# First attention: PSUM banks of a maximum pass released one by one, transposes issued a slot ahead of their readers, a memset behind the first normalisation

## The chip, the cores and the metric

The kernel runs on one core of one Trainium2 chip. The metric is the device time of one execution in microseconds (us), lower is better. A core has a matrix engine (TensorE, in the rows PE, with PEld for its weight loads), a vector engine (VectorE, DVE), a scalar engine (ScalarE, ACT), GpSimd (POOL), and queues of DMA transfers issued here by SyncE (SP). The engines work side by side, each through its own instructions in order, and wait for one another on semaphores. TensorE writes its results to PSUM, eight banks of 128 partitions by 512 fp32 numbers; DVE and ACT read them there.

## The reference, cut to what matters

Two transformer blocks on x (4 batches, 256 tokens, width 128) with a context of the same shape. Each block has a cross attention and a feed-forward part. The change lies in the first attention, with 16 heads of 8 numbers each:

```python
x = x + _L0_xattn_ref(_layernorm(x), ctx_1024, ctx_1024, ...)   # H = 16, D_K = 8
x = x + _L0_ffn_ref(_layernorm(x), ...)                          # gate, merged experts, gelu
x = x + _L1_xattn_ref(_layernorm(x), ctx_1024, ctx_1024, ...)    # H = 16, DK = 64, 128 memory keys
x = x + _L1_ffn_ref(_layernorm(x), ...)                          # router, top 2 of 8, conv
# _L0_xattn_ref: q, k, v = projections; then for each batch and head
scores = jnp.einsum('bhqd,bhkd->bhqk', q, k) / jnp.sqrt(jnp.float32(D_K))
stable = scores - jnp.max(scores, axis=-1, keepdims=True)
e = jnp.exp(stable)
attn = e / jnp.sum(e, axis=-1, keepdims=True)
ctx = jnp.einsum('bhqk,bhkd->bhqd', attn, v)   # then @ Wo.T + bo
```

## The kernel before

A function `schedule()` writes a list of units by hand. A unit is one piece of TensorE work with the PSUM banks that it fills and the engines that read them ("a" for ACT, "v" for DVE), or a step without a bank. Every engine walks the same list and does its own part, so the list is the order of all engines. When a unit fills a bank, TensorE first waits until the last reader of that bank is done; those waits are worked out from the list (`before`, lines 311 to 321). A wait blocks all that stands behind it on TensorE.

Banks come from a ring counter. `small` takes the next bank of a group, `double` takes two: it first rounds the counter up to an even number. In the first attention the units use banks 4 to 7 (`narrow0`), while banks 0 to 3 hold the scores.

The units of the first attention, for batch b:
- `xt0`: two transposes of the normalised rows `xn` (L541), copied to `xt` by ACT (L846). `k0`, `q0`: projections, two sets of four heads each; `q0` reads `xt`. ACT (L833), or DVE for batch 0 (L1212), moves them to SBUF.
- `a0` (b, u), u = 0 to 7: a first pass over the scores in bf16, for a pair of head groups, into two banks. DVE takes the row maximum of both banks in one `tensor_reduce` of 128x1024 numbers into `nm0` (L1222) and then adds one to `a0_read_v`. This is the maximum pass; there are 32 of them.
- `t0`: transposes of `nm0` (L575) after the passes of the batch (or of its first half, in batch 0); DVE adds them to `q0` (L1230), so that the scores come out with the maximum taken off.
- `s0` (b, u): the scores in fp32 into banks 0, 1 or 2, 3; ACT takes the exponential (L853). `o0`: the products with `v0`, copied by ACT (L860). `d0`, `w0`: sums and heads put together, DVE reciprocal (L1242), the output product and the residual (L1247).
- beside them, to fill TensorE: `v0` (L1204), `v1` (L1259), `k1` (L880) for the second attention, and `xt1`, `g1` (transposes and gate of the feed-forward part, ACT L846 and L867).

The attention runs in 16 slots (b, g), b = 0 to 3, g = 0 to 3. A slot has two or three `a0` passes of what is due next, two `s0` units, then the units of the table `dense[b, g]`, then `o0`. The table sets where `xt0`, `q0`, `xt1` and `g1` stand.

POOL clears buffers, takes the inverse root for the layer norm (L978, L979), and sets the whole of `v0` to one (L985) before DVE writes the values over the first columns of each head. That memset stands right behind the inverse root of batch 0, while DVE does `normalise(0, 0)` (L1101), which needs the same root.

## Time and profile before

| | |
|---|---|
| median of 3 runs | 408.55 us (404.74 to 410.23) |
| the profiled execution | 405.28 us; span from first to last instruction 403.5 us |
| mean granted TensorE clock | 0.935 of full speed |
| TensorE busy | 340.3 us (84%) |
| DVE busy | 235.6 us (58%) |
| ACT busy | 168.9 us (42%) |
| POOL busy | 140.3 us (35%) |
| chain that ended last | PE 62%, DVE 25%, issue 6%, POOL 3% |
| maximum passes (L1222) | 32 instructions, 38.0 us, mean 1221 ns |
| first attention | about 4.4 to 119 us of the span |

The busy share says that TensorE sets the pace, but not everywhere: the chain of work that ended last has a quarter of its length on DVE. How much a change is worth in the first attention is read from what TensorE waits for there, slot by slot, and from the granted clock of each stretch. The clock has two levels here, 1.00 (2.4 GHz) and 0.50 (1.2 GHz).

### The profile page before, as it was taken

Reading aid. Unit: us, or ns where it says so; the run is one execution under the profiler, and the core shown is the slowest. Engines: PE = TensorE matmul, PEld = TensorE weight load, DVE = VectorE, ACT = ScalarE, POOL = GpSimd, SP = SyncE. Lnnn points to the kernel's source line nnn. Section 1 sums busy time; section 2 is a strip of 40 time slices with the busy share of each in tenths; the row PEclk is TensorE's granted clock in tenths of the full one; section 3 lists DMA queues with packets and bytes.
Section 4 is the critical chain, followed back from the end, with each engine's and each line's share of the span. In section 5 each row is a group of like instructions: output and inputs, shape, how many; then the busy total and the mean of one; then the engine's idle time right before and its main releaser. Section 6 shows DMA issues by size and latency. Waiting matters only on the chain.

```text
span 403.5 us, 7191 instructions
## 1 busy us (share of the span) xinstructions
PE 340.3 (84%) x2740; PEld 221.6 (55%) x2740; DVE 235.6 (58%) x427; ACT 168.9 (42%) x279; POOL 140.3 (35%) x162
## 2 busy tenths in 40 slices
PE   4788888899988987787999899989999997985564
PEld 3465544455547874463666566655667553663543
DVE  5788675665444366967444344243442299798645
ACT  3235535535742437414556456525553442321001
POOL 6501000010101004100755556817575755623052
PEclk9969988989999999969999999999999997999675
DMA  5990000002010000010000050000400040000000
GB/s 176 415 397 4 2 2 2 0 2 54 16 38 2 0 2 2 2 36 18 0 2 2 1 108 2 2 2 3 106 2 1 3 107 1 8 7 14 15 0 13
DMA packets 7952, 15.79 MB, mean 39 GB/s; under 512 B 1648, under 2 KB 5872, under 8 KB 6896
## 3 DMA queue, kind: packets, MB, share of 16 engines
q1 hardware_dynamic: 7920, 15.34, 11.9%
q8 instruction: 23, 0.38, 0.4%
q14 instruction: 9, 0.07, 0.1%
HBM read 14.71 MB, written 0.57 MB: 38 GB/s over the span
## 4 chain that ended last, share of the span: by engine, by line
PE 62%; DVE 25%; issue 6%; POOL 3%; ACT 2%; DMA 1%; POOLq 0%; DVEq 0%; ACTq 0%
PE psum L519 60%; DVE nm L1222 4%; DVE neg_max L1308 3%; DVE rden L1333 3%; DVE xn L1101 2%; DVE rden L1242 1%; POOL rstd L979 1%; ACT r_p L853 1%; DVE stats L1089 1%; PE psum L541 1%; PE psum L771 1%; DVE r_q L1114 1%; POOL late_sb L1050 1%; POOL late_sb L1051 1%; DVE r_q L1128 1%
## 5 line engine op out<-in xcount | busy, mean ns | idle before, releaser
L1308 DVE TENSOR_REDUCE neg_max<-psum 128x2 f32<-128x768 f32 x64 | 60.3, 957 | 56.1 <-PE psum L519 56.1
L921 ACT ACTIVATE r_p<-psum 128x1536 f32<-128x1536 f32 x32 | 46.5, 1453 | 60.2 <-PE psum L519 60.2
L1050 POOL TENSOR_TENSOR late_sb<-r_p 128x512 f32<-128x512 f32 x32 | 41.4, 1294 | 56.2 <-ACT r_p L921 56.0
L519 PE MATMUL psum<-r_p,r_v 128*32 128x256 f32 (+1 forms) x512 | 52.2, 399 | 5.0 <-DVE r_ko L1334 5.0
L978 POOL TENSOR_SCALAR veps<-mv 128x2 f32<-128x2 f32 x16 | 4.8, 302 | 146.9 <-DVE mv L1092 146.7
L519 PE MATMUL psum<-r_q,r_ko 64*128 64x256 f32 x384 | 47.6, 381 | 0.0
L1051 POOL TENSOR_TENSOR late_sb<-late_sb,r_p 128x512 f32<-128x512 f32 x32 | 40.7, 1271 | 2.5
L1222 DVE TENSOR_REDUCE nm<-psum 128x4 f32<-128x1024 f32 x32 | 38.0, 1221 | 5.4 <-PE psum L519 5.0
L853 ACT ACTIVATE r_p<-psum 128x1024 f32<-128x1024 f32 x32 | 31.1, 1023 | 20.0 <-PE psum L519 20.0
L519 PEld LDWEIGHTS psum<-r_p,r_v 128*32 128x32 f32 (+1 forms) x512 | 23.0, 126 | 29.9 <-issue 14.5
L519 PEld LDWEIGHTS psum<-r_q,r_ko 64*128 64x128 f32 x384 | 35.0, 191 | 7.0 <-issue 0.3
L519 PE MATMUL psum<-r_ko 32*128 32x256 f32 (+1 forms) x384 | 28.1, 367 | 3.4 <-issue 1.7
L1006 POOL TENSOR_TENSOR x_sb<-x_sb,rows_sb 128x128 f32<-128x128 f32 x32 | 13.9, 454 | 46.9 <-DVE xn L1101 46.9
L519 PEld LDWEIGHTS psum<-r_ko 32*128 32x128 f32 (+1 forms) x384 | 18.4, 160 | 14.5 <-issue 8.8
L519 PE MATMUL psum<-r_ko,r_q 64*128 64x384 bf16 x128 | 21.4, 337 | 5.2 <-DVE neg_max L1308 4.9
L1259 DVE TENSOR_TENSOR r_v<-psum,rows_sb 128x512 f32<-128x512 f32 x16 | 11.0, 690 | 19.5 <-PE psum L519 19.5
L934 ACT ACTIVATE r_ko<-psum 128x512 f32<-128x512 f32 x24 | 14.4, 598 | 16.1 <-PE psum L519 16.1
L519 PE MATMUL psum<-late_sb,ones 128*64 128x256 f32 x128 | 19.8, 389 | 1.3 <-POOL late_sb L1051 1.3
L1333 DVE RECIPROCAL rden<-psum 128x256 f32<-128x256 f32 x8 | 14.0, 1755 | 10.6 <-PE psum L519 10.4
L519 PE MATMUL psum<-xt,r_w 128*64 128x256 f32 x128 | 19.3, 388 | 0.7 <-ACT xt L846 0.6
L833 ACT ACTIVATE r_ko<-psum,bias 128x256 f32<-128x256 f32 x28 | 11.8, 476 | 18.4 <-PE psum L519 18.4
L519 PE MATMUL psum<-ctx_sb,r_w 128*64 128x256 f32 (+1 forms) x96 | 19.3, 390 | 0.1
(135 smaller groups left out, 565.8 us busy)
## 6 DMA issues: line engine op xcount, KB each, us to landing
r_q<-in_tw SPq DMA_DIRECT2D x4, 1024.0 KB, 15.9
r_q<-inverse_rows SPq DMA_DIRECT2D x6, 512.0 KB, 5.7
late_sb<-in_late SPq DMA_DIRECT2D x1, 1484.0 KB, 10.1
r_ko<-in_mem_k SPq DMA_DIRECT2D x4, 256.0 KB, 3.8
rows_sb<-in_rows SPq DMA_DIRECT2D x1, 836.0 KB, 7.0
r_w<-in_wv SPq DMA_DIRECT2D x1, 512.0 KB, 10.9
r_w<-in_wk SPq DMA_DIRECT2D x1, 512.0 KB, 15.6
r_w<-in_wq SPq DMA_DIRECT2D x1, 512.0 KB, 19.6
```

The source lines that it names most:

```text
L519: return nc.tensor.matmul(o, w, m, start=start, stop=stop, skip_group_check=True)
L833: ins = nc.scalar.activation(to[:, b, g, :], bank(o, slice(j * S, (j + 1) * S)), ACT.Identity, bias=bias[:, g:g + 1])
L853: nc.scalar.activation(p0[:, n % 4].rearrange("p j k s -> p j (k s)"), psum[:, o:o + 2, :], ACT.Exp, scale=float(DK0) ** -0.5).then_inc(se ...
L921: nc.scalar.activation(p1[:, at:at + 2].rearrange("p n k s -> p n (k s)"), scores1, ACT.Exp, scale=float(DK1) ** -0.5).then_inc(sem("s1_re ...
L934: done(nc.scalar.activation(out_and_sums[:, 0:2 + b % 2:1 + b % 2, c, :], bank(o).rearrange("p (n s) -> p n s", n=2), ACT.Copy), kind)
L1006: ins = nc.gpsimd.tensor_tensor(xb[layer][:, t, :], xs[layer][:, t, :], row(key), ALU.add)
L1050: then(nc.gpsimd.tensor_tensor(to, p1[:, n:n + 2, 0, :], p1[:, n:n + 2, 1, :], ALU.add))
L1051: nc.gpsimd.tensor_tensor(to, to, p1[:, n:n + 2, 2, :], ALU.add).then_inc(sem("key_sum_ready"), 1)
L1222: signal(nc.vector.tensor_reduce(nm0[:, nm_buffer(b, 1 if b == 0 and u >= 4 else 0), :, at:at + ROWS0 + 1:ROWS0].rearrange("p t j -> p j t ...
L1259: signal(nc.vector.tensor_tensor(v1[:, t, cols], bank(o), row("bv1")[:, cols], ALU.add), kind)
L1308: signal(nc.vector.tensor_reduce(neg_max1[:, b % 2, qt, :, c], psum[:, o:o + 2, 0:keys], AX.X, ALU.max, negate=True), kind)
L1333: then(nc.vector.reciprocal(rd, bank(o, slice(S, 2 * S))))
```

## The change

Three things are edited.

1. The `a0` units take their banks with a new helper `two`, which doesn't round the counter up: their two banks are the next two of the ring, whatever they are (7 and 4, or 5 and 6, too). DVE takes the maximum of each bank with an instruction of its own (128x512 numbers), and each adds one to `a0_read_v`. A unit that reuses the first bank waits for the first of the two counts only. `a0` itself still waits for both of its banks before its first matmul, and `t0` for all the passes.
2. In the table, `xt0` of batches 2 and 3 moves from slot (b, 3) to the end of slot (b, 2), a slot ahead of the `q0` that reads it. `g1` of batch 1 moves from slot (2, 3) to the head of slot (3, 0), and `g1` of batch 2 from slot (3, 3) to behind the loop; `xt1` of batch 1 changes places with a `v1`.
3. POOL waits for `xn_ready` (the end of `normalise(0, 0)` on DVE) before the memset of `v0`.

```diff
+    def two(kind, key, readers, banks):
+
+        at = ring[0] % len(banks)
+        units.append((kind, key, (banks[at], banks[(at + 1) % len(banks)]), readers))
+        ring[0] += 2
+
...
-    double("a0", (0, 0), "v", everything)
+    two("a0", (0, 0), "v", everything)
...
-        (0, 2): [("k0", (2, 0), "a"), ("v0", (1,), "v"), ("norm", (0, 3), "")],
-        (0, 3): [("xt0", (2,), "a"), ("q0", (2, 0), "a"), ("t0", (1, 2), "v")],
+        (0, 2): [("k0", (2, 0), "a"), ("v0", (1,), "v"), ("xt0", (2,), "a"), ("norm", (0, 3), "")],
+        (0, 3): [("q0", (2, 0), "a"), ("t0", (1, 2), "v")],
...
-        (1, 2): [("k0", (3, 0), "a"), ("v1", (5, 0), "v"), ("norm", (1, 0), "")],
-        (1, 3): [("xt0", (3,), "a"), ("q0", (3, 0), "a"), ("xt1", (0,), "a"), ("t0", (2, 2), "v")],
+        (1, 2): [("k0", (3, 0), "a"), ("v1", (5, 0), "v"), ("xt0", (3,), "a"), ("norm", (1, 0), "")],
+        (1, 3): [("q0", (3, 0), "a"), ("xt1", (0,), "a"), ("t0", (2, 2), "v")],
...
-        (2, 3): [("xt1", (1,), "a"), ("v1", (7, 1), "v"), ("g1", (1,), "a"), ("t0", (3, 2), "v")],
-        (3, 0): [("k1", (0, 0), "a"), ("v1", (0, 0), "v")],
+        (2, 3): [("v1", (7, 1), "v"), ("xt1", (1,), "a"), ("t0", (3, 2), "v")],
+        (3, 0): [("g1", (1,), "a"), ("k1", (0, 0), "a"), ("v1", (0, 0), "v")],
...
-        (3, 3): [("xt1", (2,), "a"), ("k1", (0, 3), "a"), ("v1", (1, 1), "v"), ("g1", (2,), "a")],
+        (3, 3): [("xt1", (2,), "a"), ("k1", (0, 3), "a"), ("v1", (1, 1), "v")],
...
+    small("g1", (B - 2,), "a", wide)
     small("v1", (2, 0), "v", wide)
...
+        reads = len(banks) if kind == "a0" else 1
         for who in readers or "v":
-            read_count[kind, who] = read_count.get((kind, who), 0) + 1
+            read_count[kind, who] = read_count.get((kind, who), 0) + reads
             when_read[kind, key, who] = read_count[kind, who]
-        for k in banks:
-            last_of_bank[k] = [(f"{kind}_read_{who}", read_count[kind, who]) for who in readers or "v"]
+        for i, k in enumerate(banks):
+            later = reads - 1 - i if reads > 1 else 0
+            last_of_bank[k] = [(f"{kind}_read_{who}", read_count[kind, who] - later) for who in readers or "v"]
...
             pool.wait_ge(sem("rstd_ready"), 1)
+            pool.wait_ge(sem("xn_ready"), 1)
             nc.gpsimd.memset(v0[:, :, :, :].rearrange("p t h e -> p (t h e)"), 1.0).then_inc(sem("v0_ones"), 1)
...
-                    signal(nc.vector.tensor_reduce(
-                        nm0[:, nm_buffer(b, 1 if b == 0 and u >= 4 else 0), :, at:at + ROWS0 + 1:ROWS0].rearrange("p t j -> p j t"),
-                        psum[:, o:o + 2, :].rearrange("p j (t s) -> p j t s", t=TB), AX.X, ALU.max, negate=True), kind)
+                    for j in range(2):
+                        row_ = at + ROWS0 * j
+                        signal(nc.vector.tensor_reduce(
+                            nm0[:, nm_buffer(b, 1 if b == 0 and u >= 4 else 0), :, row_:row_ + 1],
+                            bank(index["a0", (b, u)][1][j]).rearrange("p (t s) -> p t s", t=TB).unsqueeze(2), AX.X,
+                            ALU.max, negate=True), kind)
```

TensorE, slots (1, 2) and (1, 3), before: the rows are `k0` of batch 3, `v1`, `o0`, then a pass with two score units and a pass (`r_ko` x16), `xt0` of batch 3, `q0`, `xt1` of batch 0, `t0`, and two `o0`.

```order
L519 MATMUL psum<-ctx_sb,r_ko 128x256 x2
L519 MATMUL psum<-r_w,ctx_sb 128x512
L519 MATMUL psum<-r_p,r_v 32x256 x8
L519 MATMUL psum<-r_ko 128x256 x16
L541 MATMUL psum<-early_sb,xn 128x128 x2
L519 MATMUL psum<-xt,r_ko 128x256 x2
L541 MATMUL psum<-early_sb,xn 128x128 x2
L575 MATMUL psum<-early_sb,nm 128x128 x2
L519 MATMUL psum<-r_p,r_v 32x256 x16
```

And now:

```order
L528 MATMUL psum<-ctx_sb,r_ko 128x256 x2
L528 MATMUL psum<-r_w,ctx_sb 128x512
L550 MATMUL psum<-early_sb,xn 128x128 x2
L528 MATMUL psum<-r_p,r_v 32x256 x8
L528 MATMUL psum<-r_ko 128x256 x16
L528 MATMUL psum<-xt,r_ko 128x256 x2
L550 MATMUL psum<-early_sb,xn 128x128 x2
L584 MATMUL psum<-early_sb,nm 128x128 x2
L528 MATMUL psum<-r_p,r_v 32x256 x16
```

The first pair of transposes has moved up over 24 matmuls and stands ahead of `o0`; `q0` follows the passes directly.

DVE, the first passes of batch 0, before: `q0`, the first pass, `normalise(0, 1)`, three passes, `t0`.

```order
L1212 TENSOR_TENSOR r_ko<-psum,bias0 128x512 [waits bias0_loaded,q0_filled] x2
L1222 TENSOR_REDUCE nm0<-psum 128x2x2 [waits nm0_cleared,a0_filled]
L1101 TENSOR_SCALAR xn<-x0_sb,mv,rstd 128x128 [waits rstd_ready]
L1101 TENSOR_SCALAR xn<-x0_sb,mv,rstd 128x128
L1222 TENSOR_REDUCE nm0<-psum 128x2x2 [waits a0_filled] x3
L1230 TENSOR_TENSOR r_ko<-r_ko,psum 128x512 [waits t0_filled]
```

And now:

```order
L1222 TENSOR_TENSOR r_ko<-psum,bias0 128x512 [waits bias0_loaded,q0_filled] x2
L1234 TENSOR_REDUCE nm0<-psum 128x2 [waits nm0_cleared,a0_filled]
L1234 TENSOR_REDUCE nm0<-psum 128x2
L1111 TENSOR_SCALAR xn<-x0_sb,mv,rstd 128x128 [waits rstd_ready]
L1111 TENSOR_SCALAR xn<-x0_sb,mv,rstd 128x128
L1234 TENSOR_REDUCE nm0<-psum 128x2 [waits a0_filled]
L1234 TENSOR_REDUCE nm0<-psum 128x2
...
L1243 TENSOR_TENSOR r_ko<-r_ko,psum 128x512 [waits t0_filled]
```

Each pass is two instructions, the second without a wait of its own. The order of the engine is otherwise the same.

TensorE, slot (2, 3) and the head of slot (3, 0), before: `xt1` of batch 1, `v1`, `g1`, `t0`, two `o0`, the scores.

```order
L541 MATMUL psum<-early_sb,xn 128x128 x2
L519 MATMUL psum<-r_w,ctx_sb 128x512
L519 MATMUL psum<-xt,late_sb 128x256
L575 MATMUL psum<-early_sb,nm 128x128 x2
L519 MATMUL psum<-r_p,r_v 32x256 x16
L519 MATMUL psum<-r_ko 128x256 x8
```

And now:

```order
L528 MATMUL psum<-r_w,ctx_sb 128x512
L550 MATMUL psum<-early_sb,xn 128x128 x2
L584 MATMUL psum<-early_sb,nm 128x128 x2
L528 MATMUL psum<-r_p,r_v 32x256 x16
L528 MATMUL psum<-r_ko 128x256 x8
L528 MATMUL psum<-xt,late_sb 128x256
```

`g1`, which reads what ACT copies of `xt1`, has moved behind the scores.

## Rows read from the trace of the kernel before

**Rows 1.** Waits of TensorE on ACT's copies, 4 to 120 us: total, times, longest.

```profile
PE psum L519 <- ACT xt L846: 4.2, 5, 1.5
```

**Rows 2.** Timeline (start us, duration us, engine, line): the opening on four engines.

```profile
4.80 3.61 DVE L1101 TENSOR_SCALAR xn<-x_sb,mv,rstd 128x128 f32<-128x128 f32 x1 [1.17 <-POOL rstd L979]
4.82 3.51 POOL L985 MEMSET r_v<- 128x4096 f32 x1
8.53 0.69 PE L541 MATMUL psum<-early_sb,xn 128*128 128x128 f32 x2 [0.33 <-DVE xn L1101]
9.26 0.39 ACT L846 ACTIVATE xt<-psum 128x256 f32<-128x256 f32 x1 [0.17 <-PE psum L541]
9.48 0.23 POOL L978 TENSOR_SCALAR veps<-mv 128x2 f32<-128x2 f32 x1 [1.15 <-DVE mv L1092]
```

**Rows 3.** Timeline of DVE: normalisations and runs of maximum passes.

```profile
13.89 1.22 DVE L1222 TENSOR_REDUCE nm<-psum 128x4 f32<-128x1024 f32 x1
31.72 0.59 DVE L1101 TENSOR_SCALAR xn<-x_sb,mv,rstd 128x128 f32<-128x128 f32 x2
38.34 3.49 DVE L1222 TENSOR_REDUCE nm<-psum 128x4 f32<-128x1024 f32 x3
48.93 0.69 DVE L1259 TENSOR_TENSOR r_v<-psum,rows_sb 128x512 f32<-128x512 f32 x1 [0.87 <-PE psum L519]
63.49 2.43 DVE L1222 TENSOR_REDUCE nm<-psum 128x4 f32<-128x1024 f32 x2
```

**Rows 4.** Timeline of TensorE: the first `t0`, slots (0, 2) and (0, 3).

```profile
19.57 0.54 PE L575 MATMUL psum<-early_sb,nm 128*128 128x128 f32 x2 [1.22 <-DVE nm L1222]
34.86 1.13 PE L519 MATMUL psum<-ctx_sb,r_ko 128*128 128x256 f32 x4 [0.68 <-DVE nm L1222]
40.75 0.44 PE L541 MATMUL psum<-early_sb,xn 128*128 128x128 f32 x2 [0.68 <-DVE nm L1222]
42.06 1.10 PE L519 MATMUL psum<-xt,r_ko 128*128 128x256 f32 x4 [0.87 <-ACT xt L846]
43.00 0.38 PE L575 MATMUL psum<-early_sb,nm 128*128 128x128 f32 x2
```

**Rows 5.** The same for slots (1, 1) and (2, 1).

```profile
52.23 0.40 PE L519 MATMUL psum<-r_ko 32*128 32x256 bf16 x4 [1.02 <-DVE r_ko L1243]
53.36 1.64 PE L519 MATMUL psum<-xt,r_ko 128*128 128x256 f32 x4 [0.73 <-DVE nm L1222]
80.31 1.28 PE L519 MATMUL psum<-xt,r_ko 128*128 128x256 f32 x4 [0.69 <-DVE nm L1222]
```

**Rows 6.** The same for slot (1, 3) and what follows.

```profile
64.77 0.44 PE L541 MATMUL psum<-early_sb,xn 128*128 128x128 f32 x2
66.73 1.30 PE L519 MATMUL psum<-xt,r_ko 128*128 128x256 f32 x4 [1.51 <-ACT xt L846]
71.69 1.62 PE L519 MATMUL psum<-r_ko 32*128 32x256 bf16 x24
```

**Rows 7.** The same for slot (2, 3) and the scores after it.

```profile
91.81 0.44 PE L541 MATMUL psum<-early_sb,xn 128*128 128x128 f32 x2
92.09 1.02 PE L519 MATMUL psum<-r_w,ctx_sb 128*128 128x512 f32 x2
93.76 0.67 PE L519 MATMUL psum<-xt,late_sb 128*128 128x256 f32 x2 [0.65 <-ACT xt L846]
94.27 0.38 PE L575 MATMUL psum<-early_sb,nm 128*128 128x128 f32 x2
96.44 1.16 PE L519 MATMUL psum<-r_ko 32*128 32x256 f32 x16
```

**Rows 8.** Stretches: us, busy PE, PEld, DVE, ACT, POOL, granted clock, DMA.

```profile
53.90:57.20 3.30, 3.30 (x9) 2.05 (x7) 1.00 (x2) 0.84 (x2) 0.00 (x0) 0.50 0.02 5
67.60:70.80 3.20, 3.20 (x26) 1.68 (x28) 1.22 (x1) 1.12 (x3) 0.00 (x0) 0.50 0.03 5
173.40:180.00 6.60, 5.92 (x26) 4.91 (x26) 3.51 (x6) 0.03 (x1) 0.00 (x0) 0.50 0.00 0
```

More of the change, by code:

```diff
@@ L113, in schedule @@
         small("q0", (0, i), "v", everything)
-    double("a0", (0, 0), "v", everything)
+    two("a0", (0, 0), "v", everything)
     step("norm", (0, 1))
     for u in range(1, 3):
-        double("a0", (0, u), "v", everything)
+        two("a0", (0, u), "v", everything)
     small("k0", (1, 0), "a", everything)
     small("xt0", (1,), "a", everything)
-    double("a0", (0, 3), "v", everything)
+    two("a0", (0, 3), "v", everything)
     small("q0", (1, 0), "a", everything)
@@ L153, in schedule @@
         for key in due[:-1]:
-            double("a0", key, "v", narrow0)
+            two("a0", key, "v", narrow0)
         scores(b, g)
         for key in due[-1:]:
-            double("a0", key, "v", narrow0)
+            two("a0", key, "v", narrow0)
         place(dense[b, g], narrow0)
@@ L567, in a0 @@
                         g, rows_ = row_group(u, j)
-                        mm = matmul(bank(o + j, slice(qt * S, (qt + 1) * S)),
+                        mm = matmul(bank(index["a0", (b, u)][1][j], slice(qt * S, (qt + 1) * S)),
                                     tops(q0_sb[rows_, b, g, qt * P:(qt + 1) * P]), tops(k0_sb[rows_, b, g, :]))
@@ L572, in t0 @@
             def t0(o, b, part):
-                pe.wait_ge(sem("a0_read_v"), 8 * b + (8 if part else 4))
+                pe.wait_ge(sem("a0_read_v"), 16 * b + (16 if part else 8))
                 for qt in range(TB):
```

## The prediction

> **What bounds the kernel now.** I read the granted clock and the timeline of TensorE first, then the waits of TensorE between 4 and 120 us, which is the first attention, then DVE's timeline for the same stretch. The reader should see three things. First, TensorE is almost full there, and where it stops, it stops for 0.2 to 1.5 us at a time. The largest sum of these stops is on ACT's copy of a transpose: 4.2 us in five places [rows 1]. Second, the stops on the maximum passes come in two sorts: `k0` or `q0` waits for one bank of a pass whose other bank it doesn't need, and `t0` waits for all passes. Third, after some of the longer stops the granted clock goes from 1.00 to 0.50 while TensorE is busy without a break [rows 8]; there are three such stretches in slots of batches 1 to 3, at 53.9, 67.5 and 81.2 us. Behind 120 us the change leaves the order of the units as it is, only their banks are turned by one or two places, so I take that part as unchanged.
>
> **The memset.** DVE starts `normalise(0, 0)` at 4.80 and POOL its memset at 4.82; the first of two instructions takes 3.61 us, where two of them take 0.59 us elsewhere [rows 2, 3]. With the memset behind it, the normalisation ends at about 5.40. TensorE is busy with `k0` until 8.20 (8.53 less the wait of 0.33), so the transposes come 0.33 us earlier. Their reader doesn't: ACT is free only 0.17 us ahead of 9.26 [rows 2]. The gain is **0.16**. The memset moves from 4.82 to 5.45 and ends at 8.96. What is queued behind it on POOL is the inverse root of batch 1, which starts at 9.48 in any case because it waits for DVE. So 0.5 us of cover are left, and `normalise(0, 1)` at 15.03 has about 4 us more. Cost nothing; without this cover each us late would be one.
>
> **The split passes.** The trace has no reduce of 128x512. The nearest rows: 1.22 us for one of 1024, and 3.49 for three back to back, so (3.49 - 1.22) / 2 = 1.135 per further one: 0.085 of the 1.22 overlap. A DVE instruction that reads 512 numbers from PSUM takes 0.69 alone [rows 3]. If it overlaps as much, a half costs 0.69 - 0.085 = 0.605 and a pass 1.21, which is 0.075 more than now; 32 passes are 2.4 us of DVE. The lower bound is no extra cost, since 1024 numbers stay 1024 numbers; the upper is no overlap, 1.38 for a pass, 0.245 more. I take 0.075, since both instructions stand in the queue without a wait between them. What the halves buy: the first bank is free 1.22 - 0.69 = 0.53 us before the whole pass was.
>
> A rule of the Trainium skill speaks against the split: "VectorE: DVE Perf Modes", section "Side-by-side: where the cycles go for N=2048 bf16", gives about 150 cycles at 0.96 GHz of start for an instruction. An estimate from the Trainium skill's figure is 156 ns for each of 32 added instructions, 5.0 us of DVE, and the sum below would come out smaller by some 0.6 us. The rows with several passes in a run speak for the lower price.
>
> **Slot by slot**, time of TensorE, negative is gain.
> - To the first `t0` DVE sets the pace: pass, normalisation, three passes, `t0` at 19.57 after a stop of 1.22 [rows 4]. Four passes cost 4 x 0.075 = +0.3, the opening gives -0.16: **+0.1**. In slot (0, 1) `q0` waits 0.19 for a bank, by the same view; half of it comes back: **-0.1**.
> - Slots (0, 2), (0, 3): `k0` at 34.86 waits 0.68 for a pass whose first bank is free some 0.5 sooner. `xt0` now stands ahead of `o0` and costs there what transposes take from start to next start, 92.09 - 91.81 = 0.28 [rows 7]. So the next passes are filled 0.5 - 0.28 = 0.2 earlier. The three passes from 38.34 end at 41.83 [rows 3]; now 38.15 + 3.49 + 0.2 = 41.85, and `t0` waits for them. `t0` started at 43.00, after the stops of 0.68 and 0.87 [rows 4]. It starts at 41.9: **-1.1**, and here the stop on DVE is what is late next (about 0.6 us of it).
> - Slots (1, 1), (2, 1): `q0` at 53.36 and at 80.31 waits 0.73 and 0.69 for a pass [rows 5]. The passes began behind the reciprocal; the first bank is free at 52.18 + 0.69, and `q0` can start 0.46 earlier, twice: **-0.9**. The stop ahead of it for `d0`'s reciprocal, 1.02, stays, and likewise the one of slot (2, 1), 1.07 in the same view.
> - Slot (1, 3): `xt0` at 64.77, then 1.51 of waiting for ACT, which is in its exponentials, and `q0` at 66.73, scores at 71.69 [rows 6]. TensorE was through with the passes at about 64.66, 0.11 before `xt0` could start; now `q0` follows there. From `q0` to `t0` it is 43.00 - 42.06 = 0.94, `xt1` adds 0.28, so `t0` at 65.9; DVE's two passes end at 65.92 + 0.15, which makes it 66.1. From `t0` to the scores 96.44 - 94.27 = 2.17 [rows 4, 7]: 68.3. The difference is 3.4, less the 0.28 that `xt0` costs a slot earlier, 3.1. Of this 1.6 is the half clock: q0 to scores took 71.69 - 66.73 = 4.96, where 0.94 + 0.28 + 2.17 = 3.39 is what the same instructions take at full clock. So **-1.5** for the wait and **-1.6** for the clock.
> - Slot (2, 3): `v1` and `xt1` change places, `g1` with its wait of 0.65 and its 94.27 - 93.76 = 0.5 goes away. `t0` moves from 94.27 to 93.1, where the passes end: -1.1, and `g1` is paid in the next slot: **-0.6**. Slot (3, 3): `g1` waited 0.72 (at 111.25, the same pattern) and now stands behind `o0`, when ACT is done: **-0.7**.
> - In four slots `k0`, `g1` or `v1` starts 0.1 after TensorE was ready, because of the whole pass [rows 6, 7]: **-0.4**.
>
> Waits: 0.1 - 0.1 - 1.1 - 0.9 - 1.5 - 0.6 - 0.7 - 0.4 = -5.2. With the clock of slot (1, 3): **-6.8**. The profiled execution took 405.28 us, 1.78 more than its span of 403.5, so the sum gives 398.5 for an execution like it. But it was near the fastest of before: the median of the runs is 408.55, 3.3 above. A gain of 6.8 on that is **401.7 us**.
>
> **The rivals.**
> - *The other two half-clock stretches go too.* Slots (1, 1) and (2, 1) have 1.75 us of stops (1.02 + 0.73) ahead of theirs, and keep 1.3. The stops of slot (0, 3), 0.68 + 0.87 = 1.55, had no half clock behind them. For it: 1.3 is less than 1.55. Against: the long part, 1.02, stays. The row at 53.9 has 3.3 us of full work at 0.50, which is 1.65 at 1.00; with the like one at 81.2 it is 3.3 in sum: 401.7 - 3.3 = 398.4. The Trainium skill, "TensorE: Matmul & The Clock Gate", section "A second HAM failure mode: psum-queue depth-cycling", says that short idle times between groups of matmuls that cycle through PSUM banks make the clock go back and forth; by that rule fewer such stops give this case. Chance 0.28.
> - *DVE becomes the bound.* If halves don't overlap [rows 3], a pass costs 0.245 more. Then the four passes to the first `t0` cost +1.0 in place of +0.3, the three of (0, 3) 0.5 more, the two each of (1, 3) and (2, 3) 0.3 more: 1.8 of the 5.2 is given back, and where half-clock stretches only move elsewhere, 1.6 more. 408.55 - 3.4 = 405.2. For it: DVE is 0.6 us late at `t0` already by my sum. Against: back to back overlap in every row of more than one. Chance 0.20.
> - *It doesn't do what it says:* the stops reappear at the next wait of the same slot, since `a0` still asks for both of its banks, and the median stays within 1 us of 408.5. For it: TensorE has other waits behind each. Against: in slots (1, 3) and (2, 3) the thing waited for has long been done. Chance 0.08.
> - *Slower.* The clock: between 173.4 and 180.0 it is 0.50 with TensorE nearly full [rows 8], 6.6 us that cost at most 3.3. The change shifts all that follows by some 5 us; if the stops of the second attention and the feed-forward part now draw more of these, each costs up to 3.3. For it: four such stretches lie behind 120 us now. Against: their causes are waits that the change leaves alone. To be 2% slower, 8.2 us, with 5.2 gained, takes (8.2 + 5.2) / 3.3 = 4.1 new ones; one or two would only bring it back to 403.4 + 3.3 to 6.6. The point from which it decides is the fifth, with 408.55 - 5.2 + 5 x 3.3 = 420. Chance 0.03.
> - My forecast (waits, and one stretch of half clock): 0.41.
>
> **Numbers.** The forecast's own range is 399.5 to 404. To hold 8 in 10 the range goes down to 396.5 (all stretches gone, on a median 2 us lower than that of before) and up to 406 (DVE the bound): 396.5 to 406. About 2% is what a measurement of this kernel can tell from no change; that is 8.2 us, 400.4. Faster than that: the first rival (0.28) and a quarter of the forecast's case (0.10), 0.38. Slower by 2%: 0.03. Within: 0.59.
>
> **What would show it.** The first `normalise` takes 0.6 us in all and the memset starts behind it. A half takes 0.69 alone and 1.2 for two. The wait of TensorE on ACT's xt copy falls from 4.2 us to below 1.5. `t0` in slots (0, 3), (1, 3), (2, 3) waits for DVE, up to 0.6 us. The clock stays at 1.00 around `t0` of slot (1, 3). The last score unit of the first attention is some 5 to 8 us earlier against the start, and what follows takes as long as before. A wrong prediction would show as halves over 0.65 each back to back, as new stops on `a0` or `o0`, or as stretches at 0.50 in other places.

## The result, and the profile after

| | before | after |
|---|---|---|
| median of the runs taken side by side | 407.42 us (404.74 to 410.23, 4 runs) | 392.35 us (391.81 to 395.87, 4 runs) |
| ratio, with its 95% interval | | 0.9648 (0.9557 to 0.9738): **faster** |
| the profiled execution, and its span | 405.28 us, 403.5 us | 392.14 us, 390.3 us |
| mean granted TensorE clock in it | 0.935 | 0.955 |
| TensorE busy | 340.3 us | 334.5 us |
| DVE busy | 235.6 us | 232.7 us |
| maximum passes | 32 instructions, 38.0 us | 64 instructions, 39.7 us |

The forecast was 401.7 us, with a range of 396.5 to 406.0. The median lies 4 us below the low end, so the forecast is wrong, by its size and not by its sign. The ratios here and below leave out the runs of a kernel that lie over 1.5% above its fastest, so they aren't quite those of the medians. In the rows of after, the lines are L1234 for the maximum passes, L550 and L855 for a transpose and ACT's copy of it, L584 for `t0`, L1111 for the normalisation, L1256 for `d0`'s step on DVE, and L528 for most matmuls.

First the waits of TensorE from 4 to 120 us of after: total, times, longest.

```profile
PE psum L528 <- issue: 3.2, 5, 1.1
PE psum L550 <- DVE xn L1111: 3.0, 2, 1.9
PE psum L584 <- DVE nm L1234: 2.7, 4, 1.5
PE psum L528 <- ACT xt L855: 1.0, 2, 0.8
PE psum L528 <- DVE nm L1234: 0.2, 1, 0.2
```

The wait on ACT's copies, 4.2 us in [rows 1], is 1.0. The wait of `k0`, `q0` and others for a maximum pass was 2.6 us in five places before (the same view) and is 0.2. What is late next is `t0`, which waits for all passes: 2.7 us in four places, 1.2 in one before. The row of 3.0 holds a stop of 1.93 us at 111.29, which before stands at 122.18, outside this window; "issue" has the stops of 1.07, one of which the view of before puts down to DVE.

The opening in after, timelines of DVE, POOL, ACT and TensorE, against [rows 2]:

```profile
4.89 0.60 DVE L1111 TENSOR_SCALAR xn<-x_sb,mv,rstd 128x128 f32<-128x128 f32 x2 [1.17 <-POOL rstd L988]
5.61 3.51 POOL L995 MEMSET r_v<- 128x4096 f32 x1 [0.76 <-DVE xn L1111]
8.16 0.63 PE L550 MATMUL psum<-early_sb,xn 128*128 128x128 f32 x2
9.14 0.38 ACT L855 ACTIVATE xt<-psum 128x256 f32<-128x256 f32 x1
```

The normalisation takes 0.60 us for both instructions instead of 3.61 for the first alone. The transposes come 0.37 earlier (8.16 against 8.53), but ACT's copy only 0.12 (9.14 against 9.26). The opening also differs between executions of one kernel, by more than the change moves. The projections `q0` of batch 0, in the profile of after and in a second one of the same kernel (a_again below):

```profile
9.57 3.78 PE L528 MATMUL psum<-xt,r_ko 128*128 128x256 f32 x8 [0.78 <-ACT xt L855]
```

```profile
9.14 1.99 PE L528 MATMUL psum<-xt,r_ko 128*128 128x256 f32 x8 [0.98 <-ACT xt L855]
```

The same eight matmuls take 3.78 or 1.99 us, though the granted clock of both windows reads 1.00. So the clock in the rows doesn't show all of the time at half speed ahead of some 13 us, and the first `t0` stands at 19.66 in the one profile and at 17.31 in the other. Before, with its 3.56 us, is like the first, so these two can be compared.

DVE's runs of maximum passes in after, against 1.22 for one pass, 2.43 for two and 3.49 for three in [rows 3]:

```profile
14.00 1.28 DVE L1234 TENSOR_REDUCE nm<-psum 128x2 f32<-128x512 f32 x2
32.64 3.68 DVE L1234 TENSOR_REDUCE nm<-psum 128x2 f32<-128x512 f32 x6 [0.32 <-PE psum L528]
44.68 2.50 DVE L1234 TENSOR_REDUCE nm<-psum 128x2 f32<-128x512 f32 x4 [0.98 <-PE psum L528]
55.52 0.69 DVE L1234 TENSOR_REDUCE nm<-psum 128x2 f32<-128x512 f32 x1
```

A half takes 0.69 alone, and a run of six is 3.68 - 3.49 = 0.19 longer than three whole passes: 0.063 per pass.

TensorE in after, the places of [rows 4 to 7] (start, duration, idle time before):

```profile
19.66 0.41 PE L584 MATMUL psum<-early_sb,nm 128*128 128x128 f32 x2 [1.51 <-DVE nm L1234]
42.03 0.41 PE L584 MATMUL psum<-early_sb,nm 128*128 128x128 f32 x2 [0.75 <-DVE nm L1234]
51.15 0.40 PE L528 MATMUL psum<-r_ko 32*128 32x256 bf16 x4 [1.07 <-issue]
51.71 1.13 PE L528 MATMUL psum<-xt,r_ko 128*128 128x256 f32 x4 [0.15 <-DVE nm L1234]
62.85 0.41 PE L584 MATMUL psum<-early_sb,nm 128*128 128x128 f32 x2 [0.20 <-DVE nm L1234]
72.41 0.40 PE L528 MATMUL psum<-r_ko 32*128 32x256 bf16 x4 [1.07 <-issue]
72.96 1.13 PE L528 MATMUL psum<-xt,r_ko 128*128 128x256 f32 x4
83.87 0.41 PE L584 MATMUL psum<-early_sb,nm 128*128 128x128 f32 x2 [0.20 <-DVE nm L1234]
107.38 0.68 PE L528 MATMUL psum<-late_sb,r_ko 128*128 128x128 f32 x4 [0.52 <-DVE r_ko L1256]
```

The `t0` at 19.66, 42.03, 62.85 and 83.87 (the fifth, of the second half of batch 0, is left out) and the last `w0` cut the first attention into four stretches. The windows of the second to the fourth, first before and then after; columns: us, then busy PE, PEld, DVE, ACT, POOL (with instructions), granted clock, DMA share, GB/s.

```profile
43.00:68.24 25.24, 21.64 (x209) 13.10 (x208) 16.72 (x21) 12.90 (x22) 1.81 (x4) 0.92 0.01 2
68.24:94.27 26.03, 23.21 (x208) 12.80 (x208) 18.01 (x23) 12.55 (x22) 1.80 (x4) 0.88 0.04 11
94.27:118.28 24.01, 22.78 (x228) 11.80 (x226) 10.77 (x18) 13.85 (x25) 1.79 (x4) 1.00 0.14 34
```

```profile
42.03:62.85 20.82, 19.40 (x209) 12.02 (x209) 16.90 (x29) 12.01 (x20) 1.80 (x4) 1.00 0.01 2
62.85:83.87 21.02, 19.60 (x204) 11.36 (x205) 17.55 (x31) 12.30 (x22) 1.79 (x4) 1.00 0.01 2
83.87:107.38 23.51, 23.00 (x228) 12.29 (x229) 11.22 (x19) 14.14 (x27) 1.79 (x4) 1.00 0.17 45
```

This is where the time went. The second stretch is 25.24 - 20.82 = 4.4 us shorter: its stops fell from 25.24 - 21.64 = 3.6 to 1.4 (-2.2), and the same 209 matmuls take 21.64 - 19.40 = 2.2 less, because the clock is 1.00 and not 0.92. The third is 5.0 shorter: stops from 2.8 to 1.4 (-1.4), busy time 3.6 less, of which 0.5 is `g1`, moved to the next stretch, and 3.1 the clock, which was 0.88. In the last, where both clocks are 1.00, stops fell by 0.7 and busy time rose by 0.2, with `g1` of batch 1 come in: -0.5. With 19.57 to 19.66 at the first `t0` (+0.1) and 43.00 to 42.03 at the second (-1.0, so -1.1 in between), the first attention is 118.28 - 107.38 = 10.9 us shorter: 5.3 of it by the clock and 5.6 by waits.

Behind 107 us the order is the old one, yet the span ends 13.2 us earlier, not 10.9. The granted clock in 40 slices of the span (the page's PEclk line), before and then after:

```profile
PEclk9969988989999999969999999999999997999675
```

```profile
PEclk9969999999989999879999999999999999998876
```

Before has a dip at slice 34 that after lacks. Its window in before, and one in after that before lacks (behind the stop of 1.93 us at `xt1` of batch 3; before, the same stop has none behind it):

```profile
337.20:344.00 6.80, 6.80 (x28) 3.96 (x26) 6.50 (x13) 1.34 (x4) 2.17 (x2) 0.50 0.00 0
```

```profile
112.50:115.90 3.40, 3.40 (x9) 2.11 (x8) 1.13 (x7) 1.61 (x5) 0.00 (x0) 0.50 0.00 0
```

The first costs before 3 us or so, the second costs after 1.2: by the timelines after is 10.9 us ahead at 107, 9.7 behind its own dip, 9.9 from there to 330, 12.8 behind the dip of before, and 13.2 at the end. Both profiles have the same stop of 3.5 us ahead of that place (it ends at 335.86 before and at 325.95 after), and only one has half clock behind it.

### The profile page after: what moved, and what is told of

Same layout as the page of the kernel before. It is cut to its first block, busy times and chain, and to the rows that moved or that the text cites. A ratio compares the mean times of both kernels' runs of the same rounds, so it can differ in the third digit from the quotient of the medians.

```text
span 390.3 us, 7224 instructions
## 1 busy us (share of the span) xinstructions
PE 334.5 (86%) x2740; PEld 218.8 (56%) x2740; DVE 232.7 (60%) x459; ACT 168.1 (43%) x279; POOL 140.6 (36%) x162
## 4 chain that ended last, share of the span: by engine, by line
PE 63%; DVE 26%; issue 5%; POOL 3%; ACT 1%; DMA 1%; SPq 0%; DVEq 0%; POOLq 0%
PE psum L528 61%; DVE nm L1234 4%; DVE rden L1346 3%; DVE neg_max L1321 3%; DVE rden L1255 1%; DVE xn L1111 1%; POOL rstd L988 1%; DVE stats L1099 1%; DVE r_q L1372 1%; PE psum L550 1%; DVE r_q L1164 1%; DVE r_q L1124 1%; DMA early_sb<-in_early 1%; DVE r_q L1360 1%; POOL late_sb L1060 1%
## 5 line engine op out<-in xcount | busy, mean ns | idle before, releaser
L528 PE MATMUL psum<-r_p,r_v 128*32 128x256 f32 (+1 forms) x512 | 51.2, 389 | 5.0 <-DVE r_ko L1347 5.0
L528 PE MATMUL psum<-r_q,r_ko 64*128 64x256 f32 x384 | 46.8, 376 | 0.0
L1234 DVE TENSOR_REDUCE nm<-psum 128x2 f32<-128x512 f32 x64 | 39.7, 684 | 4.4 <-PE psum L528 4.4
L528 PEld LDWEIGHTS psum<-r_p,r_v 128*32 128x32 f32 (+1 forms) x512 | 22.7, 123 | 29.5 <-issue 14.6
L528 PEld LDWEIGHTS psum<-r_q,r_ko 64*128 64x128 f32 x384 | 34.4, 187 | 6.7
L528 PE MATMUL psum<-r_ko 32*128 32x256 f32 (+1 forms) x384 | 28.3, 366 | 3.6 <-issue 3.2
L528 PEld LDWEIGHTS psum<-r_ko 32*128 32x128 f32 (+1 forms) x384 | 18.6, 160 | 14.9 <-issue 11.9
L528 PE MATMUL psum<-r_ko,r_q 64*128 64x384 bf16 x128 | 21.4, 337 | 6.1 <-DVE neg_max L1321 5.8
L528 PE MATMUL psum<-late_sb,ones 128*64 128x256 f32 x128 | 19.4, 381 | 1.3 <-POOL late_sb L1061 1.3
L528 PE MATMUL psum<-xt,r_w 128*64 128x256 f32 x128 | 19.3, 388 | 0.7 <-ACT xt L855 0.6
L528 PE MATMUL psum<-ctx_sb,r_w 128*64 128x256 f32 (+1 forms) x96 | 19.7, 394 | 0.1
L528 PE MATMUL psum<-r_p 128*64 128x256 f32 x128 | 19.2, 379 | 0.0
```

The source lines that it names most:

```text
L528: return nc.tensor.matmul(o, w, m, start=start, stop=stop, skip_group_check=True)
L1234: signal(nc.vector.tensor_reduce(nm0[:, nm_buffer(b, 1 if b == 0 and u >= 4 else 0), :, row_:row_ + 1], bank(index["a0", (b, u)][1][j]).re ...
```

## The experiments

Each was timed in turns with the kernel before on the same chip. Since the mean clock differs from run to run, I also compare at equal clock: over the 30 runs of the kernel before in these experiments, the span follows 671.5 - 289 x clock with a spread of 1.2 us (clock 0.911 to 0.943), and "offset" is the mean distance of a kernel's runs from that line. It is what a kernel gains by other things than the clock. The line is drawn from one kernel's runs, so an offset has a doubt of 1 us at the least, and more where a kernel's clock is far from 0.925: table alone and the kernel with banks released together have nearly the same stops in their profiles (7.7 and 8.3 us in the table below) and the same median, and their offsets differ by 2.4.

| kernel | median us (range, runs) | ratio to before (95%) | mean clock | offset |
|---|---|---|---|---|
| before | 406.2 (399.78 to 412.47, 30) | 1 | 0.925 | 0 |
| after, first and again | 392.35 and 392.21 (387.75 to 395.87, 9) | 0.9648, 0.9652 | 0.945, 0.950 | -7.1, -7.7 |
| banks alone | 397.71 (396.5 to 399.45, 4) | 0.9776 (0.972 to 0.983) | 0.935 | -5.4 |
| table alone | 397.59 (395.6 to 398.97, 4) | 0.9763 (0.971 to 0.982) | 0.945 | -2.9 |
| memset alone | 406.06 (401.81 to 409.03, 9) | 1.0061 (0.999 to 1.013) | 0.926 | -0.2 |
| halves alone | 400.78 (399.64 to 408.86, 4) | 0.9836 (0.979 to 0.989) | 0.942 | +1.3 |
| after, even pairs of banks | 392.77 (389.64 to 395.32, 5) | 0.971 (0.964 to 0.978) | 0.943 | -8.2 |
| after, banks released together | 397.35 (395.92 to 399.69, 5) | 0.9823 (0.977 to 0.988) | 0.937 | -5.3 |
| before, stops filled | 397.98 (396.88 to 398.6, 5) | 0.9838 (0.979 to 0.989) | 0.947 | -1.9 |
| after, old banks behind 107 us | 393.26 (387.86 to 393.51, 5) | 0.9643 (0.957 to 0.972) | 0.945 | -8.3 |
| after, `d0` a slot later | 391.61 (390.84 to 392.39, 5) | 0.9633 (0.959 to 0.968) | 0.954 | -6.3 |
| after, nine stops filled | 389.12 (387.15 to 394.27, 5) | 0.9547 (0.949 to 0.961) | 0.950 | -8.6 |
| after, thirteen stops filled | 386.27 (384.89 to 386.76, 5) | 0.9496 (0.945 to 0.954) | 0.983 | -3.5 |

**One edit at a time.** Edit 1 alone is the kernel before with the helper `two` and the halves, edit 2 alone has only the new places in the list, edit 3 alone one line:

```diff
+    two("a0", (0, 0), "v", everything)
+            later = reads - 1 - i if reads > 1 else 0
```

> Edit 1 alone (two banks of the ring, two reduces, each bank released by its own), table and memset as before. Theory (waits closed, and a stretch of half clock less for each cluster of waits that gets short): k0 in slot (0, 2) 0.5 us, q0 in (1, 1) and (2, 1) 0.9, small ones 0.4, less 0.3 for DVE, so 1.5 of waits; the half-clock stretches that follow (1, 1) and (2, 1) go, 1.6 each: about 403 where before has 407.4. The wait on the xt copy in (1, 3) and the stretch behind it stay. Rival A (only the waits count, the clock stretches are chance): 406. Rival B (DVE is the next bound): 407 to 408.

```diff
+        (0, 2): [("k0", (2, 0), "a"), ("v0", (1,), "v"), ("xt0", (2,), "a"), ("norm", (0, 3), "")],
+        (0, 3): [("q0", (2, 0), "a"), ("t0", (1, 2), "v")],
...
+    small("g1", (B - 2,), "a", wide)
```

> Edit 2 alone (xt0 a slot ahead, g1 later), one reduce for a pass, banks taken as before, memset as before. Theory: the waits on the xt copy go: 0.6 in (0, 3), 1.5 in (1, 3), 0.6 in (2, 3), 0.7 in (3, 3), together 3.4, and the half-clock stretch behind (1, 3), 1.6: about 402.5; the stretches behind (1, 1) and (2, 1) stay. Rival A (only the waits count): 404. Rival B (DVE): no different, since DVE has no added work here.

```diff
+            pool.wait_ge(sem("xn_ready"), 1)
```

> Edit 3 alone (the memset of v0 waits for the first normalisation). Theory: normalise(0, 0) takes 0.6 us in place of 3.7, the transposes start at 8.2, and 0.2 us of it arrive at q0: 407.2, no difference to be measured. A rival, that the opening sets the phase of all that follows and changes which stretches have half clock, would show as 1.5 us or more either way.

Edit 1 and edit 2 each bring about 2.3%, edit 3 nothing that can be measured. The memset does what it should (xn takes 0.60 us there too), and its 0.12 us is below what the runs resolve. What each brings inside the first attention is read from one profile each, from the first `t0` to the last `w0`; stops are the length less TensorE's busy time:

| kernel | us | busy | stops |
|---|---|---|---|
| before | 98.71 | 87.39 | 11.32 |
| after | 87.72 | 81.88 | 5.84 |
| banks alone | 92.95 | 83.63 | 9.32 |
| table alone | 91.51 | 83.83 | 7.68 |
| halves alone | 99.61 | 87.77 | 11.84 |
| after, banks released together | 93.75 | 85.44 | 8.31 |

So the banks close 2.0 us of stops (1.5 was expected) and the table 3.6 (3.4), and each takes 3.6 to 3.8 us of busy time with it, by the clock: two stretches of half clock less, where one was expected of the table, since its pair of stops in slot (1, 1) drew none. The medians lie well below what was expected: 397.7 for 403 and 397.6 for 402.5 here, 400.8 for 408.1 with the halves alone and 398.0 for 402 to 403 with the filled stops (both further down). About 1 us of the first three is the base (407.4 was taken, 406.2 is the median of the 30 runs), and the second stretch accounts for 1.6 of the table's. The rest of these misses, 2 to 6 us, isn't settled. Which stops each edit closes shows in the idle times of TensorE. With the banks alone, and then with the table alone, slots (1, 1), (1, 3) and (2, 1):

```profile
50.73 0.40 PE L527 MATMUL psum<-r_ko 32*128 32x256 bf16 x4 [1.07 <-issue]
62.78 1.84 PE L527 MATMUL psum<-xt,r_ko 128*128 128x256 f32 x4 [1.69 <-ACT xt L854]
75.09 0.40 PE L527 MATMUL psum<-r_ko 32*128 32x256 bf16 x4 [1.07 <-issue]
```

```profile
51.47 0.40 PE L520 MATMUL psum<-r_ko 32*128 32x256 bf16 x4 [1.02 <-DVE r_ko L1244]
52.60 1.13 PE L520 MATMUL psum<-xt,r_ko 128*128 128x256 f32 x4 [0.73 <-DVE nm L1223]
73.59 0.40 PE L520 MATMUL psum<-r_ko 32*128 32x256 bf16 x4 [1.07 <-issue]
74.68 2.02 PE L520 MATMUL psum<-xt,r_ko 128*128 128x256 f32 x4 [0.68 <-DVE nm L1223]
```

The banks take away the second stop of slots (1, 1) and (2, 1) and leave the copy's, 1.69 us. The table takes away the copy's stop and leaves the pairs. A `q0` of 1.84 or 2.02 us in place of 1.13 is one at half clock: it follows the copy's stop in the one and a pair in the other.

The kernel after, run again beside the next three, to have its level on their chip:

> The changed kernel once more, beside the next three, to compare them on one chip. Theory: 8 us less than before at the same mean granted clock, and a mean clock higher by 0.02, which is worth some 5 more: 392 to 394. Rival (the first measurement had luck with the clock): 397 or more, with a mean clock like that of before, 0.925.

**Halves, pairs and the release.** Three kernels take edit 1 apart. The first is the kernel before with the halves, both counted at the second; the second is the kernel after with `double` for `a0`; the third is the kernel after with one line changed.

```diff
+                    for j in range(2):
+                        row_ = at + ROWS0 * j
+                        ins = (nc.vector.tensor_reduce(
...
+                    signal(ins, kind)
```

> The kernel before with each maximum pass split into two reduces of 128x512, both banks still released together behind the second, and banks taken as before: the price of the split alone. Theory: 1.2 to 1.3 us for a pass in place of 1.135 to 1.22, 0.075 more in each, on TensorE's path in some 10 of 32 passes: 0.5 to 0.8 us slower, 408.1. Rival B (the halves don't overlap): 0.245 more in each, 2 to 4 us slower, 409.5 to 411.

```diff
-    two("a0", (0, 0), "v", everything)
+    double("a0", (0, 0), "v", everything)
```

> The changed kernel with double in place of two for the passes: banks aligned to pairs again, so the ring skips a bank where the counter is odd, while the two reduces and the release one by one stay. It tells the ring from the release. Theory (the release is what counts): q0 and k0 still find their bank 0.5 us sooner, within 1.5 us of the changed kernel. Rival C (the packing of the ring counts, since without skipped banks every unit finds a bank whose last reader is further back): 3 us or more of the gain are lost.

```diff
-            later = reads - 1 - i if reads > 1 else 0
+            later = 0
```

> The changed kernel with both banks of a pass released behind the second reduce; ring, reduces and table as changed. Theory: the waits of 0.5 us for a bank come back in (0, 2), (1, 1), (2, 1) and four of 0.1: 1.8 us slower than the changed kernel, and about one half-clock stretch more on average: 2 to 4 us slower. Rival C: no difference above 1 us.

The release one by one is what edit 1 lives on: without it the median is 5 us higher (397.35 against 392.21), and in the table of stops above the first attention has 2.5 us more of stops and 3.6 more of busy time, with half clock again behind the pairs of slots (1, 1) and (2, 1). Rounding the counter up to even pairs costs nothing that can be told (392.77). In the third kernel the waits of TensorE from 4 to 120 us have again a row of 4.6 us where after has 0.2:

```profile
PE psum L528 <- DVE nm L1234: 4.6, 12, 0.7
```

The halves alone came out *faster* than before, 400.78, which neither theory expected: three runs lie between 399.64 and 400.91, and the fourth is 408.86, which the ratio of 0.9836 leaves out. At equal clock they cost 1.3 us, and their profile has 0.5 us more of stops, which agrees with halves that are 0.06 dearer per pass and only make every wait for a pass a little longer; the clock of these four runs was 0.942 against 0.926 beside them. Why it was higher isn't settled: the profile still has all the pairs of stops and the half clock behind them.

**The clock by itself.** The kernel before, with matmuls of no use in four of its stops, so that TensorE is busy while the wait lasts and the wait stays:

```diff
+FILL = {("q0", (2, 0)): (0, 1), ("q0", (3, 0)): (0, 2), ("a0", (2, 3)): (1, 2), ("a0", (3, 3)): (0, 2)}
+                    if spare and i == 0:
+                        for _f in range(spare[1]):
+                            matmul(bank(banks[n_], slice(0, S)), pk("wv0"), ctx_sb[:, 0:S])
```

> The kernel before, with useless fp32 matmuls of 256 columns in four of TensorE's waits (1 in slot (0, 3), 2 each in (1, 3), (1, 1) and (2, 1)), into banks that are free and overwritten after. The output is the same. All waits of real work stay, but TensorE isn't idle in them. Theory (the waits bring the half clock, and it is worth 1.6 us a stretch): the three stretches behind (1, 1), (1, 3), (2, 1) go, 402 to 403 against 406.5, mean clock up by 0.015. Rival A (the stretches come whatever TensorE does there, and only the closed waits gave time): 406 to 408.

It takes 397.98 us against 405.28 beside it, a ratio of 0.9838, with no wait of the program shortened. This is the clock's part of the gain, shown alone, though not all of it can be put down to the three stretches: these are some 10.3 us at half clock before, so 5.2 us in time, and the medians differ by 7.3. Its slot (1, 1), with two such matmuls at 48.02:

```profile
48.02 1.13 PE L522 MATMUL psum<-ctx_sb,early_sb 128*128 128x256 f32 x4
49.09 0.40 PE L522 MATMUL psum<-r_ko 32*128 32x256 bf16 x4
50.20 1.13 PE L522 MATMUL psum<-xt,r_ko 128*128 128x256 f32 x4 [0.71 <-DVE nm L1231]
```

The stop of 0.71 stays and no half clock follows. Taken over eleven profiles (before, after twice, the seven kernels so far, and the one with the old banks below), the picture is regular but not strict. Where a slot (1, 1) or (2, 1) has both stops (about 1.05 and 0.7 us), half clock began right behind in 8 of 10 places; where only the first is left, with at most 0.2 us behind it, in 0 of 10; where the first is filled, in 0 of 2. In slot (1, 3), behind the copy's stop of 1.45 us or more, in 4 of 4; where it is gone or filled to 0.56, in 0 of 7. In slot (0, 3), behind two stops of 1.5 us in sum, in 1 of 3, and behind one stop of 1.46 in none of 1.

**What was left open: banks, `d0`, and more filling.** Four last kernels, all from the kernel after. The first turns the banks behind the loop back:

```diff
+    ring[0] += 1
     small("g1", (B - 2,), "a", wide)
```

> The changed kernel, with the ring counter moved on by one place behind the loop of the first attention, so that all that follows uses the banks it used before the change. Theory A (the banks of the units behind 107 us don't matter; the 2.3 us that the profile of after gained behind 120 us are a matter of where the half clock falls): the median stays at that of the changed kernel, 392.3 within 1.5 us, and the waits behind 120 us (1.8 us at 138.6, 3.5 at 326, 5.4 at 365) keep their sizes. Rival B (other banks removed waits in the second half): the median goes up by about 2.3 us, to 394.6, at the same mean clock, and a wait behind 120 us grows by about 2 us.

The median is 393.26, 1 us from after's, at an offset of -8.3. The waits behind 120 us are the same but for one, 7.0 us where after has 5.4 and before 7.05 (at 365 to 378 us); the row behind it stands 12.3 us after the transposes of batch 2 in all three, so no time hangs on it. No wait comes or goes with the banks behind the loop. Its PEclk line has the dip at slice 34 again, as before has:

```profile
PEclk9989999999999999799999999999999996999675
```

So the 2.3 us that the profile of after gained behind 120 us belong to where the half clock falls in an execution, and not to waits. Whether that place depends on the banks, the runs can't tell. From the last `w0` to the end it is 285.1 us here and 285.2 before, both with the old banks, and 282.9 and 282.8 in the two profiles of after; but it is 281.8 with the halves alone, which have the old banks too, and the ratios of this kernel and of after (0.9643, 0.9648 and 0.9652) are the same.

```diff
-        if g == 0 and b:
-            small("d0", (b - 1,), "v", narrow0)
...
+        if g == 1 and b:
+            small("d0", (b - 1,), "v", narrow0)
```

> The changed kernel, with d0 of the batch before placed behind the scores of slot (b, 1) instead of at the end of slot (b, 0). In the changed kernel TensorE still stops 1.07 us in slots (1, 1) and (2, 1), because a first pass takes the bank that d0's reciprocal on DVE has just read. Theory A (these two stops are what is left of the chain of waits in the first attention): they go, one of at most 0.7 us may come at the next unit, and the first t0 of batch 3 stands about 1 us nearer to the start; the median falls by about 1 us to 391.3. Rival B (DVE's order decides: the reciprocal now stands ahead of the second pass, and w0, which needs it, waits instead): the same 1.07 us appear at w0 or at the passes, and the median is that of the changed kernel, or up to 1 us more.

```profile
52.59 1.12 PE L528 MATMUL psum<-r_w,ctx_sb 128*128 128x512 f32 x2 [0.95 <-DVE r_ko L1256]
73.69 1.12 PE L528 MATMUL psum<-r_w,ctx_sb 128*128 128x512 f32 x2 [0.94 <-DVE r_ko L1256]
83.74 0.41 PE L584 MATMUL psum<-early_sb,nm 128*128 128x128 f32 x2 [0.20 <-DVE nm L1234]
```

Rival B: the stop of 1.07 is one of 0.95 at the next unit that takes `d0`'s bank, `v1`, and `t0` of batch 3 stands at 83.74 instead of 83.87. In slot (3, 1), where after has no such stop, `w0` now waits 0.94 (at 93.72), and the last `w0` is 24.8 us behind that `t0` instead of 23.5. The reciprocal takes 1.76 us in both, and moving it only moves the wait for it.

```diff
+FILL = {('xt0', (1,)): (0, 2), ('t0', (0, 0)): (0, 3), ('t0', (1, 2)): (0, 1), ('a0', (2, 3)): (0, 2), ('a0', (3, 3)): (0, 2), ('xt1', (3,)): (0, 4), ('u1', (0, 0)): (0, 1), ('y1', (0,)): (0, 3), ('y1', (1,)): (0, 1)}
```

> The changed kernel, with matmuls of no use (fp32, 256 columns, into a bank that is free until the waiting unit fills it) in nine waits of TensorE up to 145 us: two at xt0 of batch 1, three at the first t0, one at t0 of slot (0, 3), two each at the a0 in slots (1, 1) and (2, 1), four at xt1 of batch 3, one at the first u1, three at y1 of batch 0 and one at y1 of batch 1. The waits themselves end when they did. Theory A (half-clock stretches follow on stops of TensorE, filled stops draw none): of the 13.7 us at half clock ahead of 120 us and at 163.7 to 170.5 in the profile of after, at least one stretch goes; the mean clock rises from 0.95 to 0.96 or more; the median falls by 1.5 to 4 us from 392.3. Rival B (where the changed kernel stands, the stretches have other causes than stops): the mean clock stays at 0.95 and the median within 1 us of 392.3, or up to 1 us above it, where the filling matmuls end later than the wait.

```diff
+FILL = {..., ('xt3', (2,)): (0, 4), ('ht', (4,)): (0, 8), ('xt3', (3,)): (0, 5), ('ht', (6,)): (0, 5)}
```

> As the kernel with nine filled waits, and the four long waits of the last layer filled too: four matmuls at xt3 of batch 2 (a wait of 2.8 us in the profile of after), eight at the ht before it ends (5.4 us), five at xt3 of batch 3 (3.2 us), five at the last pair of ht (3.2 us). In the profile of after the clock is at half for 18.8 us from 354.8 us to the end. Theory A (these stretches follow on the long stops, and TensorE's work at half clock lies on the path there): another 2 to 4 us below the kernel with nine filled waits, so about 386 to 388. Rival B (the last layer's chain runs over DVE and ACT, and TensorE's clock moves little of it): the clock rises but the median is within 1 us of the kernel with nine filled waits.

The PEclk lines of the two, nine stops filled and thirteen:

```profile
PEclk9999999999999999799999999999999999998876
```

```profile
PEclk9999999999999999789999999999999999999898
```

With nine filled stops no half clock is left ahead of 158 us, and the median is 389.12. Its runs fall in two groups (387.15 to 389.12, and 393.08 and 394.27), and the ratio of 0.9547 rests on the first three, so this step alone isn't certain. With thirteen the five runs lie between 384.89 and 386.76, all below the fastest of nine runs of after (387.75). **This version beats both kernels, by 6 us after's and by 20 us before's** (after wasn't timed beside it; each beside before, the ratios are 0.965 and 0.950). The last layer shows why its clock, 0.983, brings less than the line would give. After, and then thirteen filled, the stretch from the transposes of batch 2 to the last pair of `ht`:

```profile
352.99 0.41 PE L550 MATMUL psum<-early_sb,xn 128*128 128x128 f32 x2 [2.75 <-DVE xn L1111]
365.29 1.08 PE L780 MATMUL psum<-early_sb,r_q 128*128 128x128 f32 x4 [5.41 <-DVE r_q L1372]
376.79 4.61 PE L528 MATMUL psum<-late_sb,xt 128*128 128x8 f32 x8 [0.57 <-ACT xt L855]
384.63 0.74 PE L780 MATMUL psum<-early_sb,r_q 128*128 128x128 f32 x4 [3.24 <-DVE r_q L1372]
```

```profile
347.90 0.44 PE L553 MATMUL psum<-early_sb,xn 128*128 128x128 f32 x2 [0.93 <-DVE xn L1120]
360.17 1.11 PE L783 MATMUL psum<-early_sb,r_q 128*128 128x128 f32 x4 [3.34 <-DVE r_q L1381]
371.35 2.40 PE L531 MATMUL psum<-late_sb,xt 128*128 128x8 f32 x8 [0.56 <-ACT xt L864]
378.66 0.84 PE L783 MATMUL psum<-early_sb,r_q 128*128 128x128 f32 x4 [2.75 <-DVE r_q L1381]
```

From the first to the second row it is 12.30 us in the one and 12.27 in the other, whatever TensorE's clock: DVE's chain sets it. Only the router's matmuls (4.61 against 2.40) and what follows them gain, 19.34 against 18.49 from the second row to the last.

## Why the prediction was wrong, point by point

**What bounds the kernel** held. So did nearly every wait of the slot-by-slot sum: 5.2 us was forecast and 5.6 is what the stretches of the profile give.
- The first `t0`: +0.1 forecast, 19.57 to 19.66 measured. That is luck: in the second profile of after it stands at 17.31.
- Slots (0, 2) and (0, 3): `t0` at 41.9 forecast, at 42.03 with a stop of 0.75 on DVE measured.
- The stretch with slots (1, 1) and (1, 3): -2.2 of stops measured, where the forecast has -0.46, -1.5 and about -0.2. The one with (2, 1) and (2, 3): -1.4 measured, against -0.46, -0.65 for `g1` and some -0.3.
- The halves: 0.075 per pass forecast, 0.063 measured; the stop on DVE at `t0` was named as what is late next, and it is. The Trainium skill's figure in "VectorE: DVE Perf Modes", section "Side-by-side: where the cycles go for N=2048 bf16", by which the prediction's estimate was 0.156, is not what this instruction in a run costs.

**The step that failed** is "The rivals", where the other two half-clock stretches were given 0.28 and left out of the sum, because "the long part, 1.02, stays". They went in both profiles of after, and the first stop alone drew none in 10 places of five profiles, where the same stop with 0.7 us behind it did in 8 of 10. So in these slots the stop that stays doesn't bring the half clock by itself; closing the second one is enough. The argument for the rival, that the 1.55 us of stops in slot (0, 3) had no half clock behind them, was no firmer ground, for it rested on one execution: such a pair draws it in 1 of 3 profiles. With this rival taken, the first attention's sum is 5.2 + 1.6 + 3.3 = 10.1, where the trace shows 10.9.

**What the sum then still lacks.** That rival's 398.4 is 6.1 us above the median of 392.35 too. 2.4 us of it are the base: the forecast was made against a median of three runs, 408.55, and that of the 30 runs is 406.2. 0.8 is the rest of the first attention (10.9 less 10.1). The last 2.9 us are missed by the step "I take that part as unchanged": the waits behind 120 us are unchanged, but not the time at half clock. By span x 2 x (1 - clock) a run of before has 60 us at half clock in the mean and one of after 41; the first attention's part fell from 17.1 to 6.8 in the two profiles, so some 9 us went elsewhere. That no wait there changed with the banks is shown; what these 9 us hang on isn't settled. Seen as a whole, after gains 7 to 8 us at equal clock and (0.945 to 0.950, less 0.925) x 289 = 6 to 7 us by a higher clock, and the kernel with four filled stops shows that a part like the second comes without the first: 7.3 us. The line prices a microsecond at half clock at 289 / (2 x 404) = 0.36 us, the mean of stages in which TensorE sets the pace and others in which it doesn't; in the first attention, where it does, it costs 0.5, which is why the stretches give more to the clock and less to the waits (5.3 and 5.6) than the line.

Of the rivals, "DVE becomes the bound" and "it doesn't do what it says" are refuted by 1.22 against 1.28 us for a pass and by the waits that fell; of "slower" one new stretch did come, at 112.5 us, and cost 1.2. The rule that the first rival cites, in the Trainium skill's "TensorE: Matmul & The Clock Gate", section "A second HAM failure mode: psum-queue depth-cycling", says that short idle times between groups of matmuls that cycle through PSUM banks make the clock go back and forth. The trace agrees as far as it goes: half clock followed the pairs of stops in 8 of 10 places, and the mean clock is 0.925 before, 0.945 and 0.950 after, and 0.983 with thirteen stops filled.

## What to carry to other kernels

Where a program shows stretches at half clock behind pairs of short TensorE stops, count the stretch as part of the price of the stop: here a pair of 1.8 us costs about 1.7 us more by the clock, and closing the second was enough in 10 of 10 places. Put an estimate for it on several executions, not on one, and on the median of many. And a stop that can't be closed can be filled: useless matmuls into a bank that is free anyway gave 1.6% in the kernel before (0.9838) and 1.6% on top of the change (0.9496 against 0.965).

## What the runs showed of the hardware

- Two stops of about 1.05 and 0.7 us with 0.4 us of work between them are followed by half clock in 8 of 10 places, one stop of 1.07 in none of 10, and one of 1.45 us or more in slot (1, 3) in 4 of 4.
- A second reduce of 512 numbers from PSUM, right behind the first, costs (3.68 - 0.69) / 5 = 0.60 us, so cutting a reduce in two is almost free: 0.063 us.
- A POOL memset of 128x4096 beside a DVE instruction on SBUF stretches the latter from 0.30 (half of 0.60 for two) to 3.61 us, about the length of the memset (3.51); behind it each takes its usual time, and the program's time doesn't change (406.06 against 406.41).
- The mean clock of whole executions of one and the same program varies from 0.911 to 0.943, and 0.01 of it is 2.9 us here.
- In the opening, eight matmuls of 128x256 take 1.99 us in some executions and 3.56 to 3.78 in others, with a granted clock of 1.00 in the rows of both, and the first `t0` stands at 17.3 to 20.0 us in the profiles.
